# A decoder layer on eight cores: queries from the gated y by a weight folded on the chip, batch 0's attention between batch 1's scans, four score banks for batch 1

**Trace summary.** The page is one execution under the profiler, slowest core; times in us unless marked ns, Lnnn a source line. Parts: engine busy times, 40 slices in busy tenths (PEclk is TensorE's granted clock), DMA queues, the critical chain, the costliest instruction groups (busy, mean ns, idle before and its releaser), DMA issues.

```text
span 95.1 us, 1353 instructions; the slowest of 8 cores (89.8 to 95.1 us)
## 1 busy us (share of the span) xinstructions
PE 81.7 (86%) x437; PEld 55.3 (58%) x437; DVE 58.0 (61%) x122; ACT 56.2 (59%) x162; POOL 38.1 (40%) x56
## 2 busy tenths in 40 slices
PE   6999993899978577674999999999999999999900
PEld 2266970446566455553759877695978793554500
DVE  0225158679899999999983352424602166099971
ACT  6027949919999999994109239795990641380000
POOL 5000059998759875609910020000200464077040
PEclk9999999569999999998599999999999755799985
DMA  2899000000000000000000000000000000000001
GB/s 53 192 249 263 26 0 0 0 0 7 3 0 0 3 0 0 3 0 0 0 7 0 0 0 0 0 0 0 7 0 0 0 0 0 0 0 0 0 0 55
DMA packets 1240, 2.07 MB, mean 22 GB/s; under 512 B 145, under 2 KB 657, under 8 KB 1234
## 3 DMA queue, kind: packets, MB, share of 16 engines
q1 hardware_dynamic: 1234, 1.99, 8.2%
HBM read 1.86 MB, written 0.13 MB: 21 GB/s over the span
## 4 chain that ended last, share of the span: by engine, by line
PE 63%; DVE 19%; issue 9%; POOL 3%; ACT 2%; POOLq 1%; DVEq 0%
DVE state L1036 8%; PE M L486 7%; PE DB L378 6%; PE M L275 4%; PE YA L417 4%; PE DB L473 4%; PE SC L473 4%; PE SC L275 3%; DVE state L1042 2%; PE SC L282 2%; PE DB L479 2%; PE YA L427 2%; PE SC L479 2%; PE DB L386 2%; PE CB L275 1%
## 5 line engine op out<-in xcount | busy, mean ns | idle before, releaser
L1036 DVE TENSOR_TENSOR_SCAN state<-decay,DB 128x512 f32<-128x512 f32 x16 | 19.0, 1209 | 1.6 <-ACT decay L712 0.8
L712 ACT ACTIVATE decay<-delta,A_sb 128x124 f32<-128x124 f32 x64 | 19.3, 394 | 0.1
L920 POOL TENSOR_TENSOR rstd<-vareps,minus_half 128x1 f32<-128x1 f32 x6 | 3.4, 566 | 27.4 <-DVE vareps L1057 27.4
L386 PE MATMUL DB<-second,dub 128*128 128x128 f32 x48 | 8.1, 296 | 4.5 <-DVE state L1036 4.5
L895 POOL TENSOR_TENSOR state<-state 128x512 f32<-128x512 f32 x7 | 8.9, 1267 | 4.5 <-DVE state L1042 4.5
L1042 DVE TENSOR_TENSOR state<-state,CB 128x512 f32<-128x512 f32 x16 | 10.1, 672 | 0.5 <-PE CB L399 0.5
L386 PEld LDWEIGHTS DB<-second,dub 128*128 128x128 f32 x48 | 5.4, 147 | 6.4 <-DVE state L1036 6.3
L486 PEld LDWEIGHTS M<-vaug,probT 128*128 128x128 f32 x64 | 7.9, 192 | 0.9 <-issue 0.9
L901 POOL TENSOR_TENSOR kbd<-kT,second 128x512 f32<-128x512 f32 x8 | 8.2, 1041 | 0.0
L417 PE MATMUL YA<-state,second 128*128 128x256 f32 x28 | 8.1, 416 | 0.0
L914 POOL TENSOR_SCALAR decay<-decay 128x256 f32<-128x256 f32 x4 | 3.6, 888 | 10.8 <-DVE decay L1096 10.8
(11 more groups left out here) (163 smaller groups left out, 158.7 us busy)
## 6 DMA issues: line engine op xcount, KB each, us to landing
ffn<-in_ffn SPq DMA_DIRECT2D x1, 512.0 KB, 6.5
third<-in_third SPq DMA_DIRECT2D x1, 320.0 KB, 5.6
first<-in_first SPq DMA_DIRECT2D x1, 262.0 KB, 2.7
context<-in_context SPq DMA_DIRECT2D x1, 256.0 KB, 4.9
second<-in_second SPq DMA_DIRECT2D x1, 208.0 KB, 3.7
deltaw<-in_delta SPq DMA_DIRECT2D x1, 128.0 KB, 2.9
gatew<-in_gatew SPq DMA_DIRECT2D x1, 128.0 KB, 3.7
out_x<-x SPq DMA_DIRECT2D x2, 64.0 KB, 1.5
```

The source lines that it names most:

```text
L386: last = pe.transpose(DB[db][:, m * L:(m + 1) * L], tokens[:, m, db * P:(db + 1) * P], ident)
L712: last = fn(dst, src, ACT.Exp, scale=A_sb[:, db, g * GS + m:g * GS + m + 1])
L1036: ve.tensor_tensor_scan(flat(state[b][:, g, db]), flat(decay[b][:, g, db]), DB[db][:], 0.0, ALU.mult, ALU.add).then_inc(S["state_ready"], 1)
```

**Old kernel.**

- time, median of 3: 96.87 us (96.78 to 96.9)
- the profiled execution's own time: 96.9 us
- its span, slowest core (0): 95.1 us, mean granted TensorE clock 0.913
- spans of the other cores: 89.8 to 92.7 us, clock 0.929 to 0.966
- TensorE (PE) busy: 81.7 us, 86%
- VectorE (DVE) / ScalarE (ACT) / GpSimd (POOL) busy: 58.0 / 56.2 / 38.1 us
- chain that ended last: PE 63%, DVE 19%, issue 9%, POOL 3%

**Computes.**

```python
x = _layernorm(x + _L0_attn_ref(x, W_in, ..., W_out, b_out))          # a selective state-space layer
x = _layernorm(x + _L0_xattn_ref(x, ctx_1024, ctx_1024, Wq, Wk, Wv, Wo))
x = _layernorm(x + _L0_ffn_ref(x, w1, b1, w2, b2))

# _L0_attn_ref ends in (16 states, 128 tokens, scans in chunks of 32):
        carry = a * carry + bu
        y = jnp.einsum('bkdn,bkn->bkd', carry, c)
...
        y = y * jax.nn.silu(res)
        return y @ W_out.T + b_out
# _L0_xattn_ref (16 heads of 8):
        scores = jnp.einsum('bhqd,bhkd->bhqk', q, k) * scale
        scores = jnp.where(causal, scores, -inf)
        attn = jax.nn.softmax(scores, axis=-1)
        ctx = jnp.einsum('bhqk,bhkd->bhqd', attn, v)
# _L0_ffn_ref: rounds to 1/256, a GELU in 32 straight pieces, 128 -> 512 -> 128
def _layernorm(x, axis=-1, eps=1e-05):
    m = jnp.mean(x, axis=axis, keepdims=True)
    v = jnp.var(x, axis=axis, keepdims=True)
    return (x - m) / jnp.sqrt(v + eps)
```

**Change tried.** The weight from gated y to queries is folded on the chip: Wq is centred (the subtraction of the mean in the norm goes into the weight), multiplied with W_out, and the queries come from yg and x with these weights, without the x1 transpose; the factor 1/std of the norm goes into the scale of the exp, and the row maxima are multiplied with it. Batch 0's attention stands between batch 1's scans on all engines. Batch 1 has four score banks, three of its copies of transposed probabilities are on VectorE, and warm-ups, the sum x1 + attention and the feed-forward steps stand in another order. The load "third" carries W_out in a second layout.

```diff
-THIRD, THIRD_COLS = _columns(Wout=NBLK * D, Wq=D, Wo=D, mask=L)
+THIRD, THIRD_COLS = _columns(Wout=NBLK * D, Wout_rows=DI, Wq=D, Wo=D, mask=L, b_out=1)
...
+DVE_COPIES = [(1, 0), (1, 1), (1, 2)]
+ACT_COPIES = [(0, 0), (0, 1), (0, 2), (0, 3), (1, 3)]
...
+        X2T = slice(160, 160 + L)
+        CTXT = slice(288, 288 + L)
+        QT = [SC[1][:, 0:L], CB[:, 0:L]]
+        CENTRED, FOLDED, FOLDED_BIAS = slice(0, D), slice(D, D + DI), slice(D + DI, D + DI + 1)
         OPROJ = slice(160, 160 + D)
-        SCORES = [SC, DB]
-        HIDDEN = [[CB, SC[1]], [YA, DB[1]]]
+        SCORES = [[SC[0], SC[1], SC[0], SC[1]], [DB[0], DB[1], CB, YA]]
+        HIDDEN = [SC, DB]
+        SPARE = slice(CTXT.stop, 512)
 
         def flat(ap):
...
+            def warm_beside(b, n):
+
+                for _ in range(n):
+                    mm(M[b][0:WARM, SPARE], warm_zeros[:],
+                       warm_zeros[:].unsqueeze(1).to_broadcast([P, (SPARE.stop - SPARE.start) // WARM, WARM]),
+                       start=True, stop=True)
+
+            def warm_after_scores(n):
+
+                wait_probT(pe, 1, 2)
                 warm_up(n, CB)
...
+            def query_weight_centred():
+
+                pe.wait_ge(S["third_loaded"], 16)
+                pe.wait_ge(S["centre_ready"], 1)
+                pe.wait_ge(S["base_ready"], PB)
+                mm(SC[0][:, CENTRED], centre[:], Wq, start=True, stop=True).then_inc(S["wqc_psum"], 1)
+
+            def query_weight_folded():
+
+                pe.wait_ge(S["wqc_sb"], 1)
+                for db in range(NBLK):
+                    mm(SC[0][:, D + db * D:D + (db + 1) * D], Wout_rows[:, db * P:(db + 1) * P], wqc[:],
+                       start=True, stop=True)
+                mm(SC[0][:, FOLDED_BIAS], wqc[:], bout_column, start=True, stop=True).then_inc(S["wyq_psum"], 1)
+
+            def queries_of_x(b):
+
+                if b == 0:
+                    pe.wait_ge(S["kT_sb"], 1)
+                    pe.wait_ge(S["v_sb"], 1)
+                else:
+                    wait_products(pe, 1, NG - 1)
+                mm(QT[b], wqc[:], xT[:, b * L:(b + 1) * L], start=True, stop=False)
+
+            def queries(b):
+
+                if b == 0:
+                    pe.wait_ge(S["wyq_sb"], 2)
+                pe.wait_ge(S["y_gated"], due("y_gated", b, 1))
+                for db in range(NBLK):
+                    last = mm(QT[b], wyq[:, db, :], yg[b][:, db, :], start=False, stop=(db == NBLK - 1))
+                last.then_inc(S["q_psum"], 1)
+
             def project_out(b):
 
                 o = M[b][:, PROJ]
-                if b == 0:
-                    pe.wait_ge(S["third_loaded"], 16)
                 pe.wait_ge(S["y_gated"], due("y_gated", b, 1))
                 for db in range(NBLK):
                     last = mm(o, yg[b][:, db, :], Wout[:, db, :], start=False, stop=(db == NBLK - 1))
                 last.then_inc(S["sum1_psum"], 1)
 
-            def x1_transposed(b):
-                pe.wait_ge(S["x1_ready"], due("x1_ready", b, 1))
-                pe.transpose(M[b][:, X1T], x1[b][:], ident).then_inc(S["x1T_psum"], 1)
-
-            def queries(b):
-                pe.wait_ge(S["x1T_sb"], due("x1T_sb", b, 1))
-                mm(M[b][:, QT], Wq, x1T[b][:], start=True, stop=True).then_inc(S["q_psum"], 1)
-
             def scores(b, j):
 
-                o = SCORES[b][j % 2]
+                o = SCORES[b][j]
                 if b == 0 and j == 0:
                     pe.wait_ge(S["mask_h_ready"], 1)
                     pe.wait_ge(S["ident_h_ready"], 1)
-                    pe.wait_ge(S["base_ready"], PB)
+                    pe.wait_ge(S["wyq_sb"], 2)
                 if b == 0 and j == 1:
-                    pe.wait_ge(S["kT_sb"], 1)
-                    pe.wait_ge(S["v_sb"], 1)
+                    pe.wait_ge(S["q_sb"], due("q_sb", b, 1))
                 if b == 1 and j < 2:
 
                     pe.wait_ge(S["state_ready"], due("state_ready", 1, (NG - 1) * NBLK + j + 1))
-                if j >= 2:
+                if b == 1 and j == 2:
+                    pe.wait_ge(S["q_sb"], due("q_sb", 1, 1))
+                if b == 0 and j >= 2:
                     wait_probT(pe, b, j - 2)
                 mm(o[:], ident_h[:], mask_h[:].unsqueeze(1).to_broadcast([P, HGS, L]), start=True, stop=False)
                 pe.wait_ge(S["q_sb"], due("q_sb", b, 1))
@@ -476,11 +511,13 @@
             def probs_transposed(b, j):
                 pe.wait_ge(S["prob_ready"], due("prob_ready", b, j + 1))
                 for h in range(HGS):
-                    last = pe.transpose(SCORES[b][j % 2][:, h * L:(h + 1) * L], prob[b][:, j * HGS + h, :], ident)
+                    last = pe.transpose(SCORES[b][j][:, h * L:(h + 1) * L], prob[b][:, j * HGS + h, :], ident)
                 last.then_inc(S["probT_psum"], 1)
 
             def weigh_values(b, j):
 
+                if j == 0:
+                    pe.wait_ge(S["x1_ready"], due("x1_ready", b, 1))
                 wait_probT(pe, b, j)
                 for h in range(j * HGS, (j + 1) * HGS):
                     last = mm(M[b][:, h * (HD + 1):(h + 1) * (HD + 1)], probT[b][:, h, :], vaug[:, b, h, :],
@@ -495,7 +532,7 @@
             def attention_out(b):
 
                 pe.wait_ge(S["ctxT_sb"], due("ctxT_sb", b, 1))
-                mm(M[b][:, OPROJ], x1T[b][:], ident, start=True, stop=False)
+                mm(M[b][:, OPROJ], ident, x1[b][:], start=True, stop=False)
                 mm(M[b][:, OPROJ], ctxvT[b][:], Wo, start=False, stop=True).then_inc(S["sum2_psum"], 1)
 
...
 
                 if (b, i) == (0, 0):
                     pe.wait_ge(S["ffn_loaded"], 16)
-                    wait_products(pe, 1, NG - 1)
-                elif (b, i) == (1, 0):
-                    pe.wait_ge(S["y_gated"], due("y_gated", 1, 1))
-                else:
-
-                    wait_probT(pe, b, HG - 1)
...
             keys_values()
+            query_weight_centred()
             state_inputs(0, 1, 0)
             residual(0)
             state_inputs(0, 1, 1)
@@ -563,86 +596,84 @@
             c_broadcast(0, 1)
             state_inputs(0, 2, 0)
             state_inputs(0, 2, 1)
+            query_weight_folded()
             state_sum(0, 0)
             c_broadcast(0, 2)
             state_inputs(0, 3, 0)
             state_inputs(0, 3, 1)
             state_sum(0, 1)
+            queries_of_x(0)
             c_broadcast(0, 3)
             state_inputs(1, 0, 0)
             state_inputs(1, 0, 1)
             state_sum(0, 2)
             c_broadcast(1, 0)
             state_inputs(1, 1, 0)
+            state_sum(0, 3)
             state_inputs(1, 1, 1)
-            state_sum(0, 3)
             c_broadcast(1, 1)
+            queries(0)
+            project_out(0)
             state_inputs(1, 2, 0)
-            project_out(0)
             state_inputs(1, 2, 1)
             state_sum(1, 0)
             c_broadcast(1, 2)
+            scores(0, 0)
             state_inputs(1, 3, 0)
-            x1_transposed(0)
+            scores(0, 1)
             state_inputs(1, 3, 1)
-            queries(0)
             state_sum(1, 1)
-            c_broadcast(1, 3)
-            scores(0, 0)
-            scores(0, 1)
-            state_sum(1, 2)
-            state_sum_last()
             probs_transposed(0, 0)
-            warm_before_hidden(1)
-            project_out(1)
-            probs_transposed(0, 1)
             scores(0, 2)
             weigh_values(0, 0)
-            x1_transposed(1)
+            c_broadcast(1, 3)
+            state_sum(1, 2)
+            probs_transposed(0, 1)
             scores(0, 3)
+            weigh_values(0, 1)
+            state_sum_last()
+            queries_of_x(1)
+            probs_transposed(0, 2)
             queries(1)
-            weigh_values(0, 1)
+            project_out(1)
+            weigh_values(0, 2)
             scores(1, 0)
-            probs_transposed(0, 2)
             scores(1, 1)
             probs_transposed(0, 3)
-            weigh_values(0, 2)
+            scores(1, 2)
+            scores(1, 3)
+            weigh_values(0, 3)
             probs_transposed(1, 0)
-            weigh_values(0, 3)
             probs_transposed(1, 1)
-            scores(1, 2)
             context_transposed(0)
-            scores(1, 3)
-            attention_out(0)
             weigh_values(1, 0)
             probs_transposed(1, 2)
+            warm_beside(1, 6)
             weigh_values(1, 1)
-            warm_before_hidden(2)
-            x2_transposed(0)
+            attention_out(0)
             probs_transposed(1, 3)
             weigh_values(1, 2)
-            warm_before_hidden(2)
+            x2_transposed(0)
+            warm_beside(1, 12)
             weigh_values(1, 3)
             hidden_bias(0, 0)
             hidden(0, 0)
             context_transposed(1)
             hidden_bias(0, 1)
-            warm_after_scores(1)
             attention_out(1)
             hidden(0, 1)
```

(149 more changed lines are left out.)

10 lines of the change are left out of this document (1 added, 9 removed).

**Predicted.** VectorE's scans bound the kernel to about 51 us, then TensorE to 82.7. TensorE's list shrinks about 4.9 us, scans end about 2.3 later: net -2.6; tail gains some 0.3. Predicted 94.0 us, range 91.6 to 96.2.

**Outcome.** The kernel now needs 6.2% more time.

| | before | after |
|---|---|---|
| time, median (range) | 96.83 us (96.45 to 96.9) | 102.63 us (101.9 to 103.4) |
| ratio | | 1.062, 95% interval 1.045 to 1.080 |
| spans of the cores | 89.8 to 95.1 us | 98.2 to 100.1 us |
| mean granted clock of the cores | 0.913 to 0.966 | 0.865 to 0.913 |
| TensorE busy | 81.7 us | 85.2 us |

The change made the kernel 5.8 us slower, where 2.8 us less was forecast. The kernel before takes 94.5 to 94.8 us in executions in which no core falls some 2 us behind the rest, and mostly 96.4 to 97.0 in the others; only the two ratios of the last experiment compare with the shorter ones.

A forecast was written before the change was run, and what follows sets the result against it.

The forecast's parts named there:

- The scans would end 2.3 us later: VectorE up to about 51 us: row maxima 1.4 us, bias products and a wait 0.6, ScalarE's three copies 0.3 more.
- TensorE's list behind it shrinks by 4.9 us: TensorE, 51 to 82.7 us: 4.6 us of batch 0's attention moved ahead of the last sums, fewer wide warm-ups about -1.3.
- The clock near the end "may move either way with fewer warm-ups": Tail from 82.7 us: granted clock, 0.66 of full speed just before, may rise or fall; no time given.
- The chance of 0.08 for slower: Whole kernel: 0.08 that the change makes it slower, against 0.88 faster and 0.04 within 0.2%.
- Own banks and VectorE's copies keep the chain on TensorE: Batch 1's probabilities run back to back and VectorE takes three copies; little gain beyond the sum.
- The half down projection ahead of the hidden layer costs 0.4, the tail gains 0.3: Batch 0's first half ahead of batch 1's hidden layer: +0.4 us on TensorE; tail from 82.7 us gains some 0.3.
- The strongest way to slower: Attention work ahead of C's last broadcast on TensorE; last products wait 4 us for ScalarE; with lower end clock, 98 us.

The follow-up runs named there:

- the last experiment: Half down projection moved back behind the hidden layer: with copy moved, wide warm-ups and old second-norm order, ratio 1.006; in the changed kernel alone, ratio 1.102.

**Why the prediction was wrong.**

The forecast was 94.0 us, 2.8 less; the kernel took 102.6 us, 5.8 more, a ratio of 1.062 (1.045 to 1.080).

**The main cause of the loss is TensorE's clock.** In the changed kernel it fell to 1.2 GHz at 65.9 to 69.0 us on all eight cores and was there for 17 to 24 us of the next 25; before, it was there for 0 to 10.2 us between 60 and 87 us. Eight weighted-value matmuls took 0.79 us at the full clock and 1.88 at half. With one VectorE copy moved ahead of a norm's moments, the kernel took 101.0 us with the clock still falling; with eighteen warm-ups on zeros of 512 columns there in place of eighteen of 96, and nothing else changed, the clock stayed at 2.4 GHz beyond 80 us on every core and the time was 97.6 us. So 3.4 us of the 5.8 came back for more work of TensorE's, and 5.0 us with the copy.

Point by point:

- *The scans would end 2.3 us later.* Right in kind, 0.5 to 0.8 us too low: the last sum of y ended at 53.7 us, against 50.6 on a core of before with its clock full from 47 us on (53.5 in the changed kernel with the copy moved and wide warm-ups, 2.8 us later).
- *TensorE's list behind it shrinks by 4.9 us.* From the last sum of y to the last weighted values it took 19.9 us before, and 17.7 in that kernel with its full clock, although it has 12 wide warm-ups there and the kernel before five. So there was a gain in this part at the full clock, 2.1 us with the warm-ups counted. In the changed kernel the same stretch took 20.7 us. The step that failed is that this list was added up in durations of the full clock, as if they came with the instructions. The matmuls that were moved out of this stretch, scores and wide warm-ups, had stood between its narrow ones; what was left from 61 us on was weighted values, transposes and narrow warm-ups, with two waits of 0.55 us.
- *The clock near the end "may move either way with fewer warm-ups".* It was named, given no price and put on the tail alone. The rows of before showed 0.66 of full speed from 72.7 to 82.7 us; one core without that loss had a span of 89.8 us against 92.0 to 92.7 on most others, so 2.2 us or more were at stake already for 6.8 us at half clock. The chance of 0.08 for slower left this out.
- *Own banks and VectorE's copies keep the chain on TensorE.* Wrong in one place: one copy stood behind moments that wait for the attention's output and started 3.5 us after its transposes, and TensorE idled for it. The exps, now with a scale from SBUF, took 0.09 us more each, 2.9 us of ScalarE's over 32, which no term had. With the copy ahead, the median fell by 1.6 us (102.6 to 101.0), but the changed kernel has executions of 101.9 and of 103.3 us, and against the shorter ones it is 0.9; the clock fell at the same time as in the changed kernel.
- *The half down projection ahead of the hidden layer costs 0.4, the tail gains 0.3.* It took 1.87 us at half clock. At the full clock it waited for VectorE, and moving it back let the hidden layer start 1.4 us sooner. Moving it back in the changed kernel made that slower still, 104.3 us; there the clock came back later, at 91.8 to 95.4 us on seven of eight cores. The new order around batch 1's second norm was not looked at: at the full clock x2 came 4.9 us after the attention's output, against 1.9 before. Put back there, it gave 1.4 us of time (97.6 to 96.2); put back in the changed kernel it gave nothing, 101.9 to 104.5 us.
- *The strongest way to slower was ScalarE's backlog ahead of the last broadcast, of 4 us.* The scans and sums ended 2.8 to 3.1 us later in all; slower came by another way.

**The second cause is the new order, and it shows at the full clock.** On cores with the clock full through these stages, the changed kernel with the copy moved and wide warm-ups has a span of 93.5 to 93.7 us, the kernel before 89.8. It gains 2.1 us in the attention and gives 2.8 back ahead of it and 2.9 behind it (3.2 longer up to the transpose of x2, 1.6 us of wide warm-ups there included, and 0.3 shorter from there on). So 94.0 us was not reached even where the clock was full. With the order around the second norm and the half down projection put back as well, the time is still 1.006 (1.002 to 1.010) of the kernel before, most of whose cores run 6.8 us at half clock.

The Trainium skill, "TensorE: Matmul & The Clock Gate", section "What's actually happening", says that the array runs at half rate by default and that its own recent activity releases the other half. By that rule work taken off TensorE can slow what remains; the traces agree so far as only 1.00 and 0.50 are seen in the traces used here, but for windows in which the clock changes.

What stays open: which part of TensorE's work in 60 to 66 us lets the clock fall. It came at 65.9 to 69.0 us; two score groups put back there moved it to 68.6 to 71.7, nine wide warm-ups to 68.5 to 71.8, and removing the wait for the copy alone did not move it on seven of eight cores. Only eighteen wide warm-ups together with the copy moved held it; the eighteen were not tried without the copy. Nor was the other wait, 0.55 us for the scaled context at 63 us, tried alone: it stands ahead of each fall of the changed kernel and of the one with the copy moved, and the eighteen filled it. Idle time is not needed for a fall, as the kernel before lost the clock at 70.7 to 75.1 us on seven cores with TensorE busy throughout from 54 us on; whether it brought the fall forward is not shown.

**What to carry to other kernels.**

Before moving work off a TensorE-bound stretch, write the granted clock beside each stretch and name what will stand there afterwards; price the stretch at both clocks, since the list with less in it can be the slower one (101.0 us against 97.6 with wider warm-ups). When warm-ups or wide matmuls between narrow ones are moved, look at the granted clock of the place that they leave. When a list is reordered, check each in-order engine for a ready step behind one that waits: a copy behind moments started 3.5 us late here, and moments behind knots with a 0.7-us power behind a fraction made x2 2.6 us late.

**What the runs showed of the hardware.**

The clock fell with TensorE never idle: in the kernel before it was busy 16.00 us of 16 from 60 to 76 us on all eight cores, and on seven the clock fell at 70.7 to 75.1 us. It also stayed at half so: in the changed kernel with the copy moved ahead, TensorE was busy 5.00 us of 5 in 65 to 70, 70 to 75 and 75 to 80 us, at granted clocks of 0.61, 0.50 and 0.50. The Trainium skill, "TensorE: Matmul & The Clock Gate", section "Why this matters for your kernels", puts drops in mid-kernel down to gaps between bursts of matmuls; here the measurement decides, and work without any gap did not keep the clock.

The same work in another order can keep the clock down longer: with the half down projection moved behind the hidden layer in the changed kernel, core 7 was still at 0.58 in 90 to 95 us, where it had 1.00 in the other order, and the time rose by 1.7 us.

An exp with its bias and its scale both from SBUF kept ScalarE busy 0.375 us for 128x128 (6.0 us for 16), against 0.28 with the bias alone (4.5 for 16). The Trainium skill, "ScalarE: Activation LUTs", section "What ACT_TABLE_LOAD costs", adds about 93 ns for each operand of that kind; the traces agree, 0.09 us.
